# Scaling the turned maxima on ScalarE instead of VectorE, in two attentions ahead of mixtures of experts

## The diff under test

`keep_maxima` becomes a ScalarE instruction. In the first attention it stands at the end of ScalarE's exponents of a step: behind the second exponent and the copy of the turned attention, ahead of `cut_high` and of the copy into `att_raw`; the one for tile 1 stands ahead of step 0. In the second attention it stands between the first and the second of the four exponents. The semaphores and their counts stay the same.

```diff
--- before.py
+++ after.py
@@ -1171,8 +1171,15 @@
                 KW = KV[l]
                 NP = 2 * KW
 
+                def keep_maxima(i):
+                    act.wait_ge(s["nmt_mm"], i + 1)
+                    after(act, s["shift_in"], i * 16)
+                    fn(neg_maxT[:], (attP if l else mx[1])[0:H, 0:P], ACT.Copy, scale=1 / SHIFT).then_inc(s["nm_ready"], 1)
+
                 def step(i, u):
-                    first = isinstance(i, int) and i == 0
+                    first, left = isinstance(i, int) and i == 0, T - 1 - i if isinstance(i, int) else T
+                    if l == 0 and first:
+                        keep_maxima(1)
                     for p in range(NP):
                         half = p // KW
                         act.wait_ge(s["sc_mm"], i * NP + p + 1)
@@ -1183,8 +1190,12 @@
                             after(act, s["pv_mm"], 2 * (i - 1) + half + 1)
                             dst = probs[p]
                         fn(dst.rearrange("p (b w) -> p b w", b=2), sc[p % 2], ACT.Exp, scale=SCALE / AS ** 2).then_inc(s["exp_done"], 1)
+                        if l and p == 0 and left > 0:
+                            keep_maxima(i + 1)
                         if p == max(NP - 2, 1) and not first:
                             copy_attention(i - 1)
+                    if l == 0 and left > 1:
+                        keep_maxima(i + 2)
                     if isinstance(i, int) and 12 <= i < 12 + (1 if l else FIRST0):
                         cut_high(l, i - 12)
                     if isinstance(i, int) and i == T - 1:
@@ -1487,11 +1498,6 @@
                         v.tensor_reduce(neg_max[u][:, column(m * HM):column(m * HM) + 2 * HM - 1:2], mx[m % 2].rearrange("p (h k) -> p h k", h=HM),
                                         AX.X, ALU.max, negate=True).then_inc(s["max_read"], 1)
 
-                def keep_maxima(i):
-                    dve.wait_ge(s["nmt_mm"], i + 1)
-                    after(dve, s["shift_in"], i * 16)
-                    v.tensor_scalar(neg_maxT[:], (attP if l else mx[1])[0:H, 0:P], 1 / SHIFT, None, ALU.mult).then_inc(s["nm_ready"], 1)
-
                 def divide(i):
                     dve.wait_ge(s["ott_mm"], i + 1)
                     sums = misc.rearrange("p (h c) -> p h c", c=32)
@@ -1510,12 +1516,8 @@
 
                 def step(i, u):
                     first, left = isinstance(i, int) and i == 0, T - 1 - i if isinstance(i, int) else T
-                    if l == 0 and first:
-                        keep_maxima(1)
                     if left > 1:
                         maxima(i + 2, u, 0, SPREAD[l][1])
-                    if l and left > 0:
-                        keep_maxima(i + 1)
                     if not first:
                         divide(i - 1)
                     if left > 1:
@@ -1526,8 +1528,6 @@
                         add(i - 1)
                     if left > 1:
                         maxima(i + 2, u, SPREAD[l][2 * KW + 1], NM)
-                    if l == 0 and left > 1:
-                        keep_maxima(i + 2)
                     if isinstance(i, int) and i < 2:
                         return
                     if left > 1:
```

## The program it belongs to

```python
x = x + _L0_xattn_ref(_layernorm(x), ctx_1024, ctx_1024, ...)   # 128 keys per query
x = x + _L0_ffn_ref(_layernorm(x), ...)                          # 16 experts, top 2, and a shared one
x = x + _L1_xattn_ref(_layernorm(x), ctx_1024, ...)              # 256 keys per query
x = x + _L1_ffn_ref(_layernorm(x), ...)                          # 8 experts, top 2
# in each attention:
scores = jnp.einsum('bqhd,bkhd->bhqk', qh, kh) * scale
attn = jax.nn.softmax(scores, axis=-1)
ctx = jnp.einsum('bhqk,bkhd->bqhd', attn, vh)
out = ctx @ Wo.T + bo
```

## The kernel as it stood

| what | value |
| --- | --- |
| median of 3 runs | 905.19 us (903.49 to 907.8) |
| profiled execution, its own time | 898.87 us |
| its span | 897.0 us |
| busy: PE / DVE / ACT | 793.9 (89%) / 595.1 (66%) / 395.9 (44%) us |
| 73 to 180 us (first attention): PE / DVE / ACT busy | 94.72 / 80.12 / 58.32 us |
| 484 to 620 us (second attention): PE / DVE / ACT busy | 127.70 / 107.39 / 83.30 us |
| granted TensorE clock in both attentions up to 170 us and from 480 us | 1.00 |
| VectorE's scaling of the turned maxima in the steps, L1493 | 30 times, 0.269 us (median) |
| one ordinary step, from one scaling to the next, first / second attention | 5.25 / 7.57 us |
| ScalarE, copy of 128x256 and of 128x512 from PSUM (L1200, L1195) | 0.38 and 0.60 us |
| TensorE waiting for VectorE's division (PE L747 <- DVE L1501), 90 to 165 us | 4.0 us in 14 times |
| the same, 490 to 600 us | 2.9 us in 12 times |

### One profiled run, no edit

One profiled execution on the slowest core, in us unless ns is written; L12 is line 12 of the kernel. 1 busy time (PEld: TensorE's weight loads), 2 busy tenths in 40 slices (PEclk: granted clock), 3 DMA queues, 4 the chain that ended last, 5 costly groups with the idle time before them and its releaser, 6 DMA issues.

```text
span 897.0 us, 23505 instructions
## 1 busy us (share of the span) xinstructions
PE 793.9 (89%) x8680; PEld 592.4 (66%) x8681; DVE 595.1 (66%) x1394; ACT 395.9 (44%) x766; POOL 236.7 (26%) x200
## 2 busy tenths in 40 slices
PE   4879999799988878787979999989999999999993
PEld 3545666565657666665644666658478899999993
DVE  3345778768955565654876788875879755555552
ACT  3243556664232222222432566666866544444440
POOL 0004000100015666664004000001044554444442
PEclk9979999899999999999999999999999999999997
DMA  8864430405363222223952723327337333343331
GB/s 276 131 76 66 71 104 26 135 20 189 117 206 108 82 78 82 79 83 110 210 71 40 104 73 118 98 73 253 112 124 209 58 75 66 67 70 66 66 62 24
DMA packets 72328, 91.41 MB, mean 102 GB/s; under 512 B 14688, under 2 KB 57696, under 8 KB 72256
## 3 DMA queue, kind: packets, MB, share of 16 engines
q1 hardware_dynamic: 56608, 61.11, 29.0%
q0 software_dynamic: 13728, 27.94, 12.5%
q10 hardware_dynamic: 1920, 1.34, 0.5%
HBM read 60.86 MB, written 17.56 MB: 87 GB/s over the span
## 4 chain that ended last, share of the span: by engine, by line
PE 59%; DVE 17%; issue 7%; DMA 6%; ACT 6%; another core or an unknown queue 2%; DVEq 1%; SPq 0%; POOL 0%; POOLq 0%; ACTq 0%
PE bank L981 12%; PE bank L994 12%; PE bank L733 5%; PE bank L753 3%; PE bank L888 3%; PE bank L699 3%; DMA out<-arena,put_i 3%; PE bank L544 2%; PE bank L900 2%; PE bank L588 2%; PE bank L966 2%; PE bank L559 2%; DVE arena L1781 2%; DVE neg_max L1487 1%
## 5 line engine op out<-in xcount | busy, mean ns | idle before, releaser
L994 PE MATMUL bank<-arena 128*128 x1218 | 279.6, 273 | 5.5 <-DVE arena L1794 1.5
L1487 DVE TENSOR_REDUCE neg_max<-bank 128x2 f32<-128x512 f32 (+1 forms) x180 | 117.4, 685 | 26.8 <-PE bank L699 26.6
L1347 ACT ACTIVATE arena<-bank,router_b 128x128 f32<-128x128 f32 x312 | 87.0, 374 | 107.2 <-DMA router_b<-in_exp_b 98.4
L994 PEld LDWEIGHTS bank<-arena 128*128 128x128 f16 x1218 | 118.8, 98 | 17.8 <-issue 14.3
L981 PE MATMUL bank<-att,arena 128*128 128x128 f16 x960 | 104.6, 219 | 0.3 <-issue 0.3
L1185 ACT ACTIVATE arena<-bank 128x1024 f32<-128x1024 f32 x96 | 96.5, 1024 | 10.2 <-PE bank L718 10.1
L981 PE MATMUL bank<-arena 128*128 128x128 f16 x1128 | 96.9, 221 | 3.0 <-DVE arena L1786 2.0
L981 PE MATMUL bank<-attT,arena 128*128 128x128 f16 x912 | 99.3, 219 | 0.0
L981 PEld LDWEIGHTS bank<-att,arena 128*128 x960 | 91.7, 98 | 5.9 <-issue 0.4
L1959 POOL DMA_INDIRECT out<-arena,put_i x39 | 66.8, 1714 | 108.6 <-DVE arena L1807 74.5
L981 PEld LDWEIGHTS bank<-attT,arena 128*128 x912 | 86.5, 98 | 5.7 <-issue 0.2
(11 more groups left out here) (219 smaller groups left out, 1347.7 us busy)
## 6 DMA issues: line engine op xcount, KB each, us to landing
arena<-arena SPq DMA_DIRECT2D x96, 128.0 KB, 5.2
arena<-in_exp_up SPq DMA_DIRECT2D x16, 512.0 KB, 3.8
arena<-in_exp_b SPq DMA_DIRECT2D x39, 128.0 KB
arena<-in_ctxT SPq DMA_DIRECT2D x8, 512.0 KB, 7.4
arena<-in_exp_dn SPq DMA_DIRECT2D x16, 256.0 KB, 4.1
xn_d<-arena POOLq DMA_DIRECT2D x8, 512.0 KB, 4.6
arena<-y_d SPq DMA_DIRECT2D x8, 512.0 KB, 8.8
arena<-in_exp_dn SPq DMA_DIRECT2D x4, 1024.0 KB, 5.8
```

The source lines that it names most:

```text
L994: last = mm(yP[u], hidT[u][x][:, k], weights(e, 1, w, k * D, D), start=n == 0, stop=n == n_second - 1)
L1347: last = fn(hid[:, k * P:(k + 1) * P], upP[u][:, half, (k % 4) * P:(k % 4 + 1) * P], ACT.Relu, bias=b1_col[u][:, k:k + 1], scale=1 / WS)
L1487: v.tensor_reduce(neg_max[u][:, column(m * HM):column(m * HM) + 2 * HM - 1:2], mx[m % 2].rearrange("p (h k) -> p h k", h=HM), AX.X, ALU.ma ...
```

## Expected

TensorE was taken as the tightest engine in both attentions (94.72 of 107 us, 127.70 of 136 us). From 905.19 us, 2.1 us lost and 2.2 us gained gave 905.0 us, with 8 chances in 10 between 901.8 and 908.4.

## Measured

The kernel needs nearly the same time, 0.32% more.

The kernel with the change took 905.10 us (median of 42 runs, 896.91 to 911.62), the kernel before 901.78 us (median of 42 runs, 897.42 to 907.8). The ratio is 1.0032 with an interval of 1.0019 to 1.0045: 2.9 us slower, by 1.7 to 4.1 us. The forecast was 905.0 us against 905.19 us, no visible change; the runs of the kernel before had a lower median than the three known then. The ratio and the mean granted clocks leave out two runs in the slow state (910.97 and 911.62 us), so the clock of the kernel with the change is the mean over 42 fast runs of 44.

The account below looks back on a forecast made before the run.

Parts of the forecast that it names:

- Ordinary steps of the first attention: First attention, ordinary steps: the scaling fits ScalarE's 0.63 us idle time before the raw copy; gain zero.
- Steps 12 and 13 of the first attention: First attention: weight cut behind the scaling, raw copy 1.1 to 1.2 us later, TensorE's turn held up; 2.1 us lost.
- Second attention: 2.2 us gained: Second attention: division 0.2 us earlier in about 13 steps, 2.6 us, taken as 2.2 us since the second exponent may slip.
- The sum: Both attentions: 2.1 us lost and 2.2 us gained, no change that can be seen, 905.0 us.
- The strongest way to the slower side: Both attentions: ScalarE's instruction outlasts its gap, second exponents and TensorE slip 0.2 us; 910 us; slower by over 0.5%: 0.11.

## Looking back

### Why the prediction was right about the attentions and wrong about the time

The kernel became 0.32% slower (905.10 against 901.78 us, ratio 1.0032, 1.0019 to 1.0045). The main cause is the place of the new ScalarE instruction in the first attention: in two of its steps it stands, with its wait for TensorE, ahead of the cut of a weight piece (an instruction of 1.5 us, for whose result VectorE waits). With the cut put back ahead of it, and the rest of the change as it is, the kernel took 901.22 us (ratio 0.9990, 0.9966 to 1.0014). The two intervals don't overlap, so the order of these two instructions is what makes the kernel slower, by some 3.8 us between the two ratios. It made the first attention 2.0 us longer, and the second attention gave back 1.4 us. The other 2.3 us of the 2.9 us lie outside both attentions and go with a lower granted clock of TensorE, which the forecast didn't have; why the clock is lower is open. That the forecast of 905.0 us lies 0.1 us from the measured 905.10 us is luck: it was reckoned from 905.19 us, the median of the first three runs of the kernel before, which was 3.4 us above that of 42 runs.

1. *Ordinary steps of the first attention: no gain, no loss.* Right. Ten of them took 53.04 us after and 52.92 us before.

2. *Steps 12 and 13 of the first attention: the weight cut now stands behind a wait for the turned maxima, 2.1 us lost.* Right, at 2.0 us (80.15 to 82.15 us). VectorE waited 1.02 us for the cut, and TensorE 0.71 us for the maxima behind it. The forecast had the hold-up at TensorE's turn, which waits for the division; the new wait stands ahead of the scores instead, and that of the turn stayed as it was (0.22 us, before 0.23 us). With the cut put back ahead of the scaling, and everything else as in the change, the first attention took 80.11 us. With only a wait for the turned maxima put ahead of the cut in the kernel before, and no work moved, it took 81.71 us. Of the other 0.44 us, 0.31 us lie in the same two steps (7.24 and 6.32 us with the change, 7.09 and 6.16 us with the wait alone), where the scaling itself stands ahead of the cut: the cut of step 12 started 0.28 us behind VectorE's addition (152.57 and 152.29 us), with the wait alone 0.11 us behind it (151.93 and 151.82 us).

3. *Second attention: 2.2 us gained.* The mechanism was right, the size was not: 1.4 us. The wait of TensorE's turn for the division fell from 2.9 us to 0.2 us, and ScalarE's instruction fitted into its gap. The prediction took 0.2 us for every step from one step that it read. But the steps alternated: 7.57 and 7.48 us before, 7.41 us after, so they gained 0.16 and 0.07 us in turn. Over all steps only half of the wait that went became time. With the second attention alone on ScalarE it took 110.65 us instead of 112.12 us, and the kernel 900.18 us (ratio 0.9976, 0.9956 to 0.9995).

4. *The sum: attentions only, everything else as before.* This is the step that failed. 2.0 lost and 1.4 gained make 0.6 us, and the kernel lost 2.9 us. In the profiled execution the stages between the attentions were 1.92 us longer, and those behind the second 2.98 us; in a second profile of the same kernel the first of these was 2.3 us shorter than before and the second 2.2 us longer, so single executions don't place the loss. One part has a place and a price: at the routing behind the second attention the granted clock was 0.74 from 627 to 640 us, where it had been 1.00 before, though TensorE had been busy for 10.96 of the 11 us ahead of it. From the last addition to the residual up to an instruction of VectorE late in the routing it was 37.16 us; in the second profile of the change, without this fall, it was 34.64 us, and in the kernel before 34.65 us. So the fall costs 2.5 us where it comes. But it alone doesn't tell the change from faster kernels: it also stands in the profiles of the kernel with only the second attention on ScalarE (900.18 us) and of the one with the cut put back (901.22 us), and how often it comes over the runs no profile shows. The lower clock as such is no accident of one execution: over the runs the mean granted clock was 0.9767 (42 runs) and 0.9759 (12 later runs) with the change, against 0.9799 (35 runs) and 0.9798 (23 others) for the kernel before. Over these 42 runs of the change time and clock go together with a correlation of -0.90, and 0.001 of clock stands for 0.77 us. By that slope the difference of 0.0031 to 0.0039 is 2.4 to 3.0 us, an estimate, and with 0.6 us it gives 3.0 to 3.6 us, against 2.9 us measured in the 42 runs and 0.41% (3.7 us) in the 12. The slope is a rough one: for the second attention alone on ScalarE (1.5 us gained, 0.0016 of clock lost) it gives 0.2 us gained, and 2.2 us (0.5 to 4.0) were measured. In some executions the clock loss is inside the attention: in one profile of the change the clock fell to 0.57 in steps 12 and 13, right where TensorE now waits for VectorE.

5. *The strongest way to the slower side: ScalarE's instruction longer than its gap, 910 us.* It did not happen. The instruction took 0.26 us, 248 to 267 ns, with 0.16 us of the gap left in the second attention. The Trainium skill, "ScalarE: Activation LUTs", section "What ACT_TABLE_LOAD costs", gives 186 ns and 0.833 ns per element for an instruction with immediate scale and bias, by which 128 elements would take 293 ns, an estimate; the trace has less, and by either it fits into the gap.

What is open is why the clock falls more often. The kernels in which both attentions took another time than before had 0.9767 and 0.9759 (the change, twice) and 0.9766 (a wait alone in the first attention, and the second on ScalarE, by which the two attentions together take as long as before). Those in which only one attention did had 0.9790 (only the first on ScalarE), 0.9786 (the wait alone), 0.9783 (only the second) and 0.9796 (the change with the cut put back). So it isn't tied to scaling on ScalarE in the first attention. Each of these means is from 12 runs, but the first, from 42; the differences within the second group are not resolved. Only the 0.9766 was forecast (as 0.002 to 0.003 below before); the rest of the grouping was made after the runs. Why two such differences should draw more than one was not found, and the time of the kernel with the wait and the second attention, ratio 1.0012 (0.9990 to 1.0034), doesn't show by itself that its low clock cost anything. The Trainium skill, "TensorE: Matmul & The Clock Gate", section "Part 1: The HAM clock gate (the "warmup" mystery)", says of the start of a kernel that how many of its matmuls run at the lower clock varies between runs of the same kernel. No run here tests that at a kernel's start; at the routing, in the middle, the same kernel had a low stretch in one profile (0.74) and none in another (1.00). A filler of matmuls at the routing, to keep the clock up, was not tried.

### What to carry to other kernels

A light instruction moved to an idle engine brings its wait along, and that wait holds up all that stands behind it in the engine's order. Here 0.27 us of work moved ahead of a 1.5 us cut cost 0.94 us in each of two steps; one place further back it cost nothing. A wait that goes away is not time gained: 2.7 us less of waiting gave 1.4 us. When the steps of a loop alternate, take the gain from the mean of several, not from the one that is on the screen. And where the expected balance is under half a per cent, TensorE's granted clock can outweigh it: here the attentions account for 0.6 us and the rest of the kernel for 2.3 us. So compare its mean over the runs, not only the profile.

### What the runs showed that was not expected

The same change gave two profiled spans of 903.5 and 898.6 us with the same instructions, at mean granted clocks of 0.975 and 0.981. The clock fell with TensorE fully busy (10.96 of 11 us ahead of the fall). The low stretch at the routing appeared in four of the five profiles with the second attention on ScalarE (at 0.74 over 13 us, or 0.57 to 0.58 over 8 us), and in none of the three with it on VectorE, where it stayed at 1.00. Its price hardly varies: from the last addition to the same instruction late in the routing it is 37.16 to 37.18 us in the four profiles with the fall and 34.64 to 34.65 us in the four without. That the second attention's end, 1.4 to 1.5 us earlier, brings this about fits, but eight executions don't show it, and it doesn't fit the medians: with the second attention alone on ScalarE, where 1.5 us of gain less 2.5 us would be a loss, the kernel was faster (ratio 0.9976).
